# A fused decoder layer: low parts of the queries ahead of the context statistics, two weight loads behind the stacked queries

## The chip, the cores and the metric
The kernel runs on the eight cores of one Trainium2 chip. Each core takes 256 of the 512 tokens of one of four batches; the cores exchange nothing. The metric is the device time of one execution in microseconds, that of the slowest core. Times inside the kernel are counted from the core's first instruction.

## What is computed
One decoder layer: self attention with relative positions, cross attention to a context of 1,024 tokens with rotated keys, and a mixture of eight experts, with a layer norm after each. The first phase, which the change touches, works on these lines of the reference:

```python
# self attention, 16 heads of 16
Q = (q @ Wq + bq); K = (q @ Wk + bk); V = (q @ Wv + bv)
scores = jnp.einsum('bhid,bhjd->bhij', Q, K) / jnp.sqrt(jnp.asarray(d, q.dtype))
scores = scores + jnp.einsum('bhid,ijd->bhij', Q, rel_emb)
# cross attention, 16 heads of 64
ctx = layer_norm(context, ln_ctx_g, ln_ctx_b)
k, v = jnp.split(ctx @ Wkv, 2, axis=-1)
k = apply_rope(k, cos[None, None], sin[None, None])
```

## The kernel before
The order of all work is written out by hand, engine by engine, and semaphores carry the dependences; nothing is reordered by a planner. Each engine runs its own list strictly in order, so an instruction that waits holds up all that stands behind it on that engine. DMA transfers are issued by SP (most), ScalarE (the self attention's weights, at the start) and GpSimd.

To keep the accuracy of float32, operands are split into a high part (rounded) and a low part (the rest), and a product is made of three. For the self attention the three are stacked along the contraction: queries as (high, high, low) and keys as (high, low, high), 32 rows each. This needs rows on other partitions than they are made on, so the parts take a way through DMA.

- **Queries.** TensorE projects them (L593), ScalarE writes the high parts (L1025, two chunks), DVE the low parts (`query_rest`, L1242, two chunks), SP stores both to `scr_q` in device memory (L412, two transfers of 256 KB), waits for both to land and reads them back as `qst` (L421, six of 128 KB).
- **Keys.** The same with `high_keys` (L1028) and `key_rest` (L1237), but from `k_hl` straight to `kst` (L441, twelve transfers of 128 KB), queued on SP behind the `qst` loads. The relative products of the first two heads are stored (L432) between the ninth and the rest.
- **Context.** Four loads of 256 KB bring 1,024 context tokens into `c_in`. DVE takes the statistics of each (`context_stats`, L1251), then their mean and variance over all four (`layer_norm_stats`, L135 to L149). ScalarE normalises a pair of tiles at a time (L1043), TensorE turns it (`turn_context`, L623), DVE applies gain and shift (L1285), ScalarE (L1047) and DVE or GpSimd (L381) split it.
- **Weights of the cross attention, first half.** `stage_0[:, 0]` holds those of the keys, `stage_0[:, 1]` those of the values, 512 KB each. ScalarE rounds them (`split_weights`, L1039), GpSimd makes the low part for the keys (L481), DVE that for the values (`split_values_weights`, L1270).
- **Trigonometric table** `trig`, 384 KB: GpSimd negates one set of sines (L503), after which DVE may rotate keys (`rotate`, L1300 to L1302) and GpSimd adds the two halves (L510).

In the first phase TensorE's list is: projections, `turn_context(0)`, self values, `turn_context(1)`, cross keys of tile 0, relative product 0 (L691, the first that reads `qst`), first half of cross values of tile 0 (L644, the first that reads the value weights), relative product 1, second half of values 0, `turn_context(2)`, relative product 2, cross keys of tile 1 (which wait until `rotate(0)` has freed their bank), and so on until the first scores (L698). ScalarE's list around it is: rounding of key weights, normalising of pair 1, high parts of context pair 0, rounding of value weights, normalising of pair 2, copy of relative product 0 (L1092), high parts of pair 1. DVE's is: gain of pair 0, self values 0, low parts of context pair 0, gain of pair 1, low part of the value weights, `rotate(0)`, self values 1, gain of pair 2. Later phases (the loop over heads, cross attention, experts) depend on the end of this one and are not touched.

Of the kernel before, what the change touches and what calls it, by code (L numbers as in the profile page):

```python
# [59 lines left out]
CT = CS // P  # L60
# [97 lines left out]
def decoder_layer(nc, io, out, ctx):  # L158
# [37 lines left out]
    trig = m.sb("trig", [P, 3 * CT * XD // 2])  # L196
# [62 lines left out]
    w_in = [[m.sem(f"w{half}_{what}_in") for what in ("keys", "values")] for half in range(2)]  # L259
# [91 lines left out]
    def near(n):  # L351

        return 2 * P if n < H else 3 * P
# [44 lines left out]
    @block.sync  # L398
    def _(sp):

        sp.dma_start(x_t[:, 0], io["xT"][0]).then_inc(xq_in, 16)
        sp.dma_start(vectors[:], io["vectors"]).then_inc(vec_in, 16)
        sp.dma_start(x_t[:, 1], io["xT"][1]).then_inc(xk_in, 16)
        for i in range(CT // 2):
            src = io["ctx"].rearrange("(p i t) n -> i p t n", p=P, t=2)[i]
            sp.dma_start(c_in[:, 2 * i:2 * i + 2, :], src).then_inc(ctx_in[i], 16)
        sp.dma_start(stage_0[:, 0], io["xWkv"][0, 0]).then_inc(w_in[0][0], 16)


        for c in range(KC):  # L410
            sp.wait_ge(q_lo, c + 1)
            sp.dma_start(scr_q[:, c * P:(c + 1) * P, :].rearrange("t p n -> p t n"), q_hl[:, :, c, :].bitcast(F32)).then_inc(qscr_out, 16)  # L412
        sp.dma_start(stage_0[:, 1], io["xWkv"][0, 1]).then_inc(w_in[0][1], 16)
        sp.dma_start(trig[:], io["trig"]).then_inc(trig_in, 16)
        sp.wait_ge(qscr_out, 16 * KC)
        sp.wait_ge(q_zero, 1)
        for r, part_q in enumerate(PARTS_Q):
            for a in range(2):
                r0 = r * HP + a * DH
                src = scr_q[part_q].rearrange("(pr a d) n -> a d pr n", a=2, d=DH)[a]  # L420
                sp.dma_start(qst[r0:r0 + DH, :, a, :].bitcast(F32), src).then_inc(q_in, 16)  # L421


        def relative_out(mm):
            first = P if mm < H // 2 else 0
            last = RW if mm < R_PLACES else RDATA
            sp.wait_ge(r_done, 2 * mm + 2)
            if mm >= R_PLACES:
                read = mm - R_PLACES
                sp.wait_ge(b_in[read % 3], 16 * (read // 3 + 1))  # L430
            dst = scr_r[mm % R_PLACES, :, 0:P * RW].rearrange("h (i w) -> i h w", w=RW)[:, :, first:last]
            sp.dma_start(dst, r_sb[:, mm % 2, :, first:last]).then_inc(r_out[mm % 2], 16)  # L432


        sp.wait_ge(k_lo, KC)
        for r, part_k in enumerate(PARTS_K):
            if r == STACK - 1:
                relative_out(0)
            for j in range(P // HP):
                dst = kst[r * HP:(r + 1) * HP].rearrange("x (c j) n -> x j c n", j=P // HP)[:, j]  # L440
                sp.dma_start(dst.bitcast(F32), k_hl[j * HP:(j + 1) * HP, part_k].bitcast(F32)).then_inc(k_in, 16)  # L441
        for mm in range(NM):
            if mm + 1 < NM:
                relative_out(mm + 1)
            sp.wait_ge(r_out[mm % 2], 16 * (mm // 2 + 1))
            if mm >= 3:
                sp.wait_ge(ttr_done, 2 * (mm - 3) + 2)
            else:
                sp.wait_ge(tails_zero, 2)
            start = 2 * P if mm < H // 2 else P - 1  # L450
            src = scr_r[mm % R_PLACES, :, start:start + P * (RW - 1)].rearrange("h (i w) -> i h w", w=RW - 1)[:, :, 0:near(2 * mm)]
            sp.dma_start(bias[:, mm % 3, :, 0:near(2 * mm)], src).then_inc(b_in[mm % 3], 16)


        sp.wait_ge(ttr_done, N)
        sp.dma_start(w_q[:], io["xWq"]).then_inc(wq2_in, 16)

        sp.wait_ge(kk_mm, PIECES)
        sp.dma_start(xw_o[:], io["xWo"]).then_inc(wo2_in, 16)

        sp.wait_ge(pv2_mm, ND // 2)
        sp.dma_start(gate_and_bias[:], io["gate_and_bias"]).then_inc(gate_in, 16)
        sp.dma_start(shared_w[:], io["shared_w"]).then_inc(shared_in, 16)
        for t in range(QT):

            sp.wait_ge(norm_done, 3 * QT + t + 1)
            sp.dma_start(out[t * P:(t + 1) * P], normed[:, t, :]).then_inc(stored, 16)
        sp.wait_ge(stored, 16 * QT)
# [113 lines left out]
    def _(pe):  # L582
# [50 lines left out]
        def products(i, kv_, bank, done, chunks):  # L633

            half, t, _, _ = kv(i)
            pe.wait_ge(whi_done, KC * (2 * half + kv_ + 1))
            if kv_ == 0:
                pe.wait_ge(wlok_done, half + 1)
            else:
                pe.wait_ge(wlov_done, KC * (half + 1))  # L640
            pe.wait_ge(clo_done, (t // 2 + 1) if half == 0 else CT // 2)
            for c in chunks:
                for n, (a, w) in enumerate(((c_hi, w_hi), (c_lo, w_hi), (c_hi, w_lo))):
                    mm = pe.matmul(ps[:, bank, :], a[:, t, c, :], w[:, kv_, c, :], start=(c == n == 0), stop=(c == KC - 1 and n == 2))  # L644
            if c == KC - 1:
                mm.then_inc(done, 1)
# [367 lines left out]
    def _(act):  # L1014
# [44 lines left out]
        def values(i):  # L1059
            _, t, _, val = kv(i)  # L1060
            if i == CT:

                act.wait_ge(r_out[0], 16 * (NM // 2))
                act.wait_ge(r_out[1], 16 * (NM // 2))
            act.wait_ge(vv_mm, i + 1)
            act.copy(val[:, t, :], ps[:, values_bank(i), :]).then_inc(vv_done, 1)

        def high_key(i):
            _, t, (k_hi, _), _ = kv(i)
            if i == 0:  # L1070

                act.wait_ge(k_in, 16 * STACK * (P // HP))
                act.wait_ge(qscr_out, 16 * KC)
            act.wait_ge(kt_mm, i + 1)
            act.copy(k_hi[:, :, t * P:(t + 1) * P], ps[:, turned_bank(i), :].rearrange("p (h k) -> p h k", k=P)).then_inc(khi_done, 1)
# [156 lines left out]
    def _(dve):  # L1232
# [7 lines left out]
        def query_rest(c):  # L1240
            dve.wait_ge(q_hi, c + 1)
            dve.scalar_tensor_tensor(q_hl[:, 1, c, :], ps[:, PREP_Q[c], 0:NQ], bias_qk[:, 0, c:c + 1], q_hl[:, 0, c, :].bitcast(F32),  # L1242
                                     ALU.add, ALU.subtract).then_inc(q_lo, 1)
# [4 lines left out]
        def context_stats(i):  # L1248
            dve.wait_ge(ctx_in[i], 16)
            for t in range(2):  # L1250
                dve.bn_stats(c_stats[:, 2 * i + t, :], c_in[:, 2 * i + t, :]).then_inc(c_st, 1)  # L1251

        dve.wait_ge(vec_in, 16)
        context_stats(0)
        query_rest(0)
        query_rest(1)
        for i in range(1, CT // 2):
            context_stats(i)
        dve.wait_ge(c_st, CT)
        layer_norm_stats(dve, link, c_stats, CT, c_mean[:], c_var[:], c_work, cvar_done)  # L1260
# [348 lines left out]
```

## Time and profile before

| what | value |
| --- | --- |
| runs shown | 262.71, 273.35 and 261.35 us, median 262.71 |
| profiled execution | 260.26 us |
| its span on the slowest core (core 3) | 258.2 us |
| spans of the eight cores | 252.1 to 258.2 us |
| TensorE, DVE, ScalarE, GpSimd busy | 89%, 72%, 50%, 34% |

The profile is of one execution and, where no core is named, of core 3. A busy TensorE is not TensorE at its peak, since its instructions overlap and their ends are modelled. "Idle before" names what released an engine after it had stood. The chain of waits is followed back from the last instruction: at each step to what released it.

### The profile page before, as it was taken

The page shows a single profiled execution, that of the slowest core. Times are in us where ns is not written, and L with a number is a line of the kernel's source. Part 1 is how long each engine was busy: PE and PEld are TensorE (multiplying, and loading weights), DVE is VectorE, ACT ScalarE, POOL GpSimd, SP SyncE. Part 2 cuts the span into 40 slices and gives each one's busy share as a digit, 9 for nine tenths or more (in the row PEclk, how much of TensorE's full clock was granted, in tenths as well). Part 3 has the DMA queues.
Part 4 walks back from the last instruction along what each step waited for, and adds up shares of the span by engine and source line. Part 5 has one row for each costly group of instructions (what it writes and reads, how often), then busy time and mean ns, then how long its engine had stood idle before and what let it go on. Part 6 is the DMA issues. An engine that isn't in the chain of part 4 may idle for free.

```text
span 258.2 us, 5006 instructions; the slowest of 8 cores (252.1 to 258.2 us)
## 1 busy us (share of the span) xinstructions
PE 230.9 (89%) x1752; PEld 167.9 (65%) x1752; DVE 187.1 (72%) x393; ACT 128.1 (50%) x278; POOL 88.5 (34%) x94
## 2 busy tenths in 40 slices
PE   7728796989999899999989998999999998989980
PEld 6426583868777577787866565666666666867760
DVE  2368373668787888437669799999999868656654
ACT  1246554777788955533565343354453333013671
POOL 6145353310511302110364325186533236000550
PEclk9998799799999999999999999999999999999996
DMA  5999858896877640400000000437993000000001
GB/s 142 273 297 181 197 151 237 153 303 182 217 239 244 188 122 0 162 3 0 3 1 0 3 1 3 156 50 89 158 206 78 0 1 3 0 0 3 0 0 42
DMA packets 16184, 26.39 MB, mean 102 GB/s; under 512 B 1600, under 2 KB 12608, under 8 KB 15904
## 3 DMA queue, kind: packets, MB, share of 16 engines
q1 hardware_dynamic: 13376, 20.04, 28.3%
q0 software_dynamic: 2064, 4.98, 10.3%
q10 hardware_dynamic: 720, 1.05, 1.4%
q8 instruction: 14, 0.23, 0.4%
q14 instruction: 10, 0.08, 0.2%
HBM read 20.83 MB, written 6.55 MB: 106 GB/s over the span
## 4 chain that ended last, share of the span: by engine, by line
PE 68%; DMA 13%; DVE 7%; issue 5%; ACT 4%; POOL 2%; SPq 1%; DVEq 0%; ACTq 0%; POOLq 0%
PE ps L644 14%; PE ps L867 10%; PE ps L847 10%; PE ps L710 5%; DMA scratch_r<-r_sb 4%; PE ps L876 3%; DMA ctx_in<-in_ctx 3%; PE ps L895 3%; PE ps L673 3%; DMA qst<-scratch_q 3%; PE ps L810 3%; PE ps L724 3%; DMA scratch_q<-q_hl 2%; PE ps L954 2%; PE ps L970 2%
## 5 line engine op out<-in xcount | busy, mean ns | idle before, releaser
L1187 ACT ACTIVATE probs<-ps 128x512 f32<-128x512 f32 x64 | 35.7, 600 | 44.1 <-PE ps L847 44.1
L510 POOL TENSOR_TENSOR key<-rot_a,rot_b 128x512 f32<-128x512 f32 x16 | 21.0, 1310 | 82.4 <-DVE rot_b L1302 73.2
L1443 DVE TENSOR_SCALAR probs<-probs 128x512 f32<-128x512 f32 x64 | 42.1, 674 | 8.1 <-ACT probs L1187 7.9
L867 PE MATMUL ps<-probs,val 128*64 128x256 f32 x256 | 34.4, 391 | 0.0
L847 PE MATMUL ps<-q,k_h 64*128 64x256 f32 x256 | 31.3, 303 | 0.8 <-ACT probs L1187 0.8
L847 PEld LDWEIGHTS ps<-q,k_h 64*128 64x128 f32 x256 | 22.0, 185 | 11.8 <-issue 11.4
L644 PE MATMUL ps<-w_hi,c_hi 128*128 128x512 f32 x64 | 29.0, 453 | 0.2 <-DVE w_lo L1270 0.2
L560 POOL TENSOR_TENSOR acc_p<-acc_p,probs 128x512 f32<-128x512 f32 x15 | 19.3, 1289 | 25.9 <-DVE probs L1443 25.9
L1330 DVE CUSTOM_DVE_ANT_0 sc<-ps,bias 128x512 f32<-128x512 f32 x32 | 21.6, 682 | 6.9 <-PE ps L698 6.9
L644 PE MATMUL ps<-w_hi,c_lo 128*128 128x512 f32 x64 | 26.0, 406 | 0.0
L644 PE MATMUL ps<-w_lo,c_hi 128*128 128x512 f32 x64 | 25.7, 401 | 0.0
L1098 ACT ACTIVATE probs<-sc,neg_max 128x512 f32<-128x512 f32 x32 | 23.5, 734 | 3.3 <-DVE neg_max L1330 2.3
L1092 ACT COPY r_sb<-ps 128x256 f32<-128x256 f32 (+1 forms) x32 | 13.8, 432 | 16.9 <-PE ps L691 12.1
L710 PE MATMUL ps<-ident,probs 128*128 128x128 f32 x128 | 19.7, 276 | 2.6 <-DVE probs_t L1338 2.0
L1338 DVE COPY probs_t<-ps 128x512 f32<-128x512 f32 x21 | 14.4, 687 | 10.0 <-PE ps L710 10.0
L867 PEld LDWEIGHTS ps<-probs,val 128*64 128x64 f32 x256 | 15.9, 136 | 8.7
L710 PEld LDWEIGHTS ps<-ident,probs 128*128 128x128 f32 x128 | 14.7, 141 | 9.8 <-issue 6.3
L847 PE MATMUL ps<-q,k_l 64*128 64x256 f32 x128 | 18.1, 278 | 0.0
L691 PE MATMUL ps<-rel_x,qst 96*128 96x256 f32 (+1 forms) x32 | 12.7, 397 | 5.9 <-DMA qst<-scratch_q 3.0
L1428 DVE RECIPROCAL rec<-ps 128x128 f32<-128x128 f32 x16 | 15.2, 951 | 1.7 <-PE ps L876 1.7
L557 POOL TENSOR_TENSOR acc_p<-probs 128x512 f32<-128x512 f32 x8 | 10.5, 1310 | 13.8 <-DVE probs L1443 13.8
L393 POOL TENSOR_TENSOR result<-result,part 128x512 f32<-128x512 f32 x6 | 6.9, 1155 | 24.0 <-ACT part L1216 24.0
(178 smaller groups left out, 469.0 us busy)
## 6 DMA issues: line engine op xcount, KB each, us to landing
scratch_r<-r_sb SPq DMA_DIRECT2D x12, 384.0 KB, 3.0
bias<-scratch_r SPq DMA_DIRECT2D x8, 384.0 KB, 4.0
bias<-scratch_r SPq DMA_DIRECT2D x8, 256.0 KB, 4.1
kst<-k_hl SPq DMA_DIRECT2D x12, 128.0 KB, 5.0
moe_up<-in_upT POOLq DMA_DIRECT2D x4, 352.0 KB, 5.8
ctx_in<-in_ctx SPq DMA_DIRECT2D x4, 256.0 KB, 9.6
stage<-in_xWkv SPq DMA_DIRECT2D x2, 512.0 KB, 10.4
scratch_r<-r_sb SPq DMA_DIRECT2D x4, 256.0 KB, 3.5
```

Source lines behind the costliest of these rows:

```text
L510: pool.tensor_tensor(key[:, i % 2], rot_a[:].rearrange("p h a d -> p h (a d)"), rot_b[:].rearrange("p h a d -> p h (a d)"), ALU.add).then_ ...
L560: pool.tensor_tensor(acc_p[:, p % 2], acc_p[:, p % 2], probs_2[:, b % PROBS], ALU.add).then_inc(accp_done, 1)
L644: mm = pe.matmul(ps[:, bank, :], a[:, t, c, :], w[:, kv_, c, :], start=(c == n == 0), stop=(c == KC - 1 and n == 2))
L710: mm = pe.transpose(ps[:, PT_BANK, s * P:(s + 1) * P], probs_1[:, u % P1_RING, s * P:(s + 1) * P], ident[:])
L847: mm = pe.matmul(ps[:, (2 * d + a) % S_RING, kk * NQ:(kk + 1) * NQ], k_part[mine, pair, keys_at], q2[mine, p % 2, part_q, :], start=(n == ...
L867: mm = pe.matmul(ps[a * XD:(a + 1) * XD, XO_BANKS[p % 2], 0:NQ], val[:, 2 * j + kk, h * XD:(h + 1) * XD], probs_2[:, (2 * d + a) % PROBS, ...
L1098: act.activation(probs_1[:, n % P1_RING, :], sc[:, n % SC_RING, :], ACT.Exp, scale=-1.0, bias=neg_max[:, n:n + 1], accum_out=den[:, n:n + ...
L1187: act.activation(probs_2[:, b % PROBS], ps[:, b % S_RING, :], ACT.Exp, scale=XD ** -0.5).then_inc(exp2_done, 1)
L1330: dve.tensor_tensor_reduce(sc[:, n % SC_RING, :], ps[:, S_BANKS[n % 2], :], bias[:, mm % 3, n % 2, :], -DH ** -0.5, BIG, ALU.add, ALU.min, ...
L1338: dve.tensor_copy(probs_t[:, quad % 2, u % 4, :], ps[:, PT_BANK, :]).then_inc(pt_dve, 1)
L1428: dve.reciprocal(rec[:, cols], ps[:, bank, at + part_ * P:at + (part_ + 1) * P]).then_inc(rec_done, 1)
L1443: dve.tensor_scalar(probs_2[:, b % PROBS], probs_2[:, b % PROBS], CLIP_HI, CLIP_LO, ALU.min, ALU.max).then_inc(clip_done, 1)
```

## The change
On DVE, `query_rest(0)` and `query_rest(1)` now stand ahead of the statistics of the first context pair instead of behind them. On SP, the load of the value weights and that of the table are issued behind the six loads of the stacked queries instead of ahead of the wait for the stored queries. No transfer and no instruction is added or dropped.

```diff
@@ -410,8 +410,6 @@
         for c in range(KC):
             sp.wait_ge(q_lo, c + 1)
             sp.dma_start(scr_q[:, c * P:(c + 1) * P, :].rearrange("t p n -> p t n"), q_hl[:, :, c, :].bitcast(F32)).then_inc(qscr_out, 16)
-        sp.dma_start(stage_0[:, 1], io["xWkv"][0, 1]).then_inc(w_in[0][1], 16)
-        sp.dma_start(trig[:], io["trig"]).then_inc(trig_in, 16)
         sp.wait_ge(qscr_out, 16 * KC)
         sp.wait_ge(q_zero, 1)
         for r, part_q in enumerate(PARTS_Q):
@@ -419,6 +417,10 @@
                 r0 = r * HP + a * DH
                 src = scr_q[part_q].rearrange("(pr a d) n -> a d pr n", a=2, d=DH)[a]
                 sp.dma_start(qst[r0:r0 + DH, :, a, :].bitcast(F32), src).then_inc(q_in, 16)
+
+
+        sp.dma_start(stage_0[:, 1], io["xWkv"][0, 1]).then_inc(w_in[0][1], 16)
+        sp.dma_start(trig[:], io["trig"]).then_inc(trig_in, 16)
 
 
         def relative_out(mm):
@@ -1251,10 +1253,9 @@
                 dve.bn_stats(c_stats[:, 2 * i + t, :], c_in[:, 2 * i + t, :]).then_inc(c_st, 1)
 
         dve.wait_ge(vec_in, 16)
-        context_stats(0)
         query_rest(0)
         query_rest(1)
-        for i in range(1, CT // 2):
+        for i in range(CT // 2):
             context_stats(i)
         dve.wait_ge(c_st, CT)
         layer_norm_stats(dve, link, c_stats, CT, c_mean[:], c_var[:], c_work, cvar_done)
```

## Rows read from the trace of the kernel before

**Rows 1.** Spans and mean granted clock, by core.
```profile
core 3: 258.2 us, clock 0.972
core 4: 252.1 us, clock 0.984
```

**Rows 2.** Chain that ended last, whole span, by engine, from the page.
```profile
PE 68%; DMA 13%; DVE 7%; issue 5%; ACT 4%; POOL 2%; SPq 1%; DVEq 0%; ACTq 0%; POOLq 0%
```

**Rows 3.** The chain in order of time, core 3: start, us, what.
```profile
20.30 7.24 DMA qst<-scratch_q
...
31.38 1.79 PE ps L644 x6
...
38.03 5.19 DMA scratch_r<-r_sb
```

**Rows 4.** Timeline of TensorE: start, us, instruction; core 3 twice, then core 4.
```profile
27.59 0.38 PE L691 MATMUL ps<-rel_x,qst 96*128 96x256 f32 x1 [3.04 <-DMA qst<-scratch_q]
27.81 0.46 PE L644 MATMUL ps<-w_hi,c_hi 128*128 128x512 f32 x1
...
25.97 0.47 PE L644 MATMUL ps<-w_hi,c_hi 128*128 128x512 f32 x1 [0.76 <-DVE w_lo L1270]
```

**Rows 5.** Timelines of ScalarE, DVE and GpSimd, core 3.
```profile
7.60 0.48 ACT L1025 ACTIVATE q_hl<-ps,vectors 128x256 fp32r<-128x256 f32 x1 [0.32 <-PE ps L593]
21.60 1.04 ACT L1039 CAST w_hi<-stage 128x1024 fp32r<-128x1024 f32 x1
...
10.11 0.75 DVE L1251 BATCH_NORM_STATS2 c_stats<-ctx_in 128x6 f32<-128x256 f32 x2 [7.07 <-DMA ctx_in<-in_ctx]
10.78 0.86 DVE L1242 SCALAR_TENSOR_TENSOR q_hl<-ps,vectors,q_hl 128x256 fp32r<-128x256 f32 x2
24.10 1.22 DVE L1270 TENSOR_TENSOR w_lo<-stage,w_hi 128x1024 fp32r<-128x1024 f32 x1
...
23.73 0.88 POOL L503 TENSOR_SCALAR trig<-trig 128x256 f32<-128x256 f32 x1 [1.58 <-DMA trig<-in_trig]
```

**Rows 6.** Timeline of SP's queue, core 3: start and us of each issue.
```profile
4.70 0.78 SPq L407 DMA_DIRECT2D stage<-in_xWkv  x1
11.28 0.90 SPq L412 DMA_DIRECT2D scratch_q<-q_hl  x2
12.22 0.54 SPq L413 DMA_DIRECT2D stage<-in_xWkv  x1
12.80 1.10 SPq L414 DMA_DIRECT2D trig<-in_trig  x1
18.04 2.69 SPq L421 DMA_DIRECT2D qst<-scratch_q  x6
20.77 5.16 SPq L441 DMA_DIRECT2D kst<-k_hl  x8
```

**Rows 7.** Issues of 4.70, 11.28, 11.71, 12.22, 12.80, 18.04: last number us to landing.
```profile
stage<-in_xWkv SPq DMA_DIRECT2D x1, 512.0 KB, 11.6
scratch_q<-q_hl SPq DMA_DIRECT2D x1, 256.0 KB, 5.3
scratch_q<-q_hl SPq DMA_DIRECT2D x1, 256.0 KB, 6.3
stage<-in_xWkv SPq DMA_DIRECT2D x1, 512.0 KB, 9.2
trig<-in_trig SPq DMA_DIRECT2D x1, 384.0 KB, 10.8
qst<-scratch_q SPq DMA_DIRECT2D x1, 128.0 KB, 3.2
```

**Rows 8.** Windows, core 3: length, busy by engine, granted clock, DMA share, GB/s.
```profile
18.00:19.00 1.00, 0.09 (x1) 0.12 (x2) 0.30 (x1) 1.00 (x3) 0.00 (x0) 0.72 0.63 183
21.00:24.00 3.00, 3.00 (x15) 2.47 (x14) 2.42 (x5) 2.57 (x4) 1.42 (x2) 0.86 1.12 168
28.00:33.00 5.00, 5.00 (x18) 4.00 (x18) 0.99 (x2) 3.81 (x8) 1.28 (x1) 0.66 0.71 198
```

## The prediction, made blind

> **What bounds the kernel now.** I read the spans of the cores first, to know which core is timed, then the chain of waits, then the first 30 us engine by engine, last the landings of the single transfers and the load on the DMA engines. Core 3 is the slowest with 258.2 us and core 4 the fastest with 252.1 [rows 1]. The execution as a whole took 260.26 us, so 2.06 us lie around the span. Over the whole span the chain is 68% TensorE and 13% DMA [rows 2]. The edit touches only the first phase, and there DMA sets the pace. The chain goes through the second store of the projected queries, 6.3 us from its issue [rows 7], and the load of the stacked queries, 7.24 us from the last issue at 20.30 [rows 3]. At 27.59 TensorE stops waiting: it stood 3.04 us in front of the first relative product, and the first values product follows at 27.81 [rows 4]. Behind that TensorE works almost without a gap until the chain meets the next store at 38.03 [rows 3]. So what comes later at 27.81 comes later at the end, and the question is what ends last there after the edit.
>
> **DVE part.** The high parts of the queries are ready at about 8.08 (7.60 + 0.48), but DVE stands in the first context statistics until the context lands at 10.11 and makes the low parts at 10.78 to 11.64 [rows 5]. After the edit the second low part waits only for ScalarE: 8.08 + 0.43 = about 8.5, hence 3.1 us earlier. The statistics lose nothing: their first pair still starts at 10.11, since it waited for its data. The work moved ahead of it (0.86 us) lies in that idle time. Cost: nothing. If that cover were gone it would cost 0.86 us.
>
> **What the 3.1 us are worth.** SP can issue the query stores at about 8.2 and 8.6, where it did at 11.28 and 11.7 [rows 6]. But the keys' weights, issued at 4.70, landed 11.6 us later, at 16.3. The two query stores landed at 16.6 (11.28 + 5.3) and 18.0 (11.71 + 6.3) [rows 7]. The stores came in right behind a transfer issued 6.6 us before them, on the same queue. Had the data been held up only by the late issue, the store would have landed at some distance of its own from the issue, not 0.3 us behind the weights. I read that as a queue that works through its data in order, so an earlier issue puts the stores at the same place, behind the same 512 KB. I take 0 as the gain, with 0 and 3.1 us as its bounds.
>
> The Trainium skill ("DMA: Bandwidth & Descriptors", Queues, rings and completion order) says that each DMA engine consumes its descriptors in ring order, though completions need not be in order. By that rule the gain of the early issue is 0; without it, 3.1 us. That completions overtake is seen: the first stacked load, issued at 18.04, landed at 21.2, ahead of the table at 23.6 [rows 6, 7].
>
> **SP part.** Two issues move behind six. Before, the value weights (issued 12.22) landed at 12.22 + 9.2 = 21.4 and the table (12.80) at 23.6 [rows 6, 7]. Of the eight issues that are passed or pass, none is dropped. The six stacked loads are issued from 18.04 to 20.73 as soon as the query stores have landed. With an unchanged landing they keep these times; the weights then go out at 20.8 and the table at 21.3, and the twelve key transfers behind them, first issued at 20.77, start 0.54 + 1.10 = 1.64 us later. What needs them, the first scores, comes only after the relative store of 38.03 [rows 3], so this is covered; without that cover it would cost the 1.64 us.
>
> The bytes are the same, so I count the end of the whole group: weights, table, stacked loads. Before, it ended with the last stacked load at 27.5. The DMA engines were busy 1.12 of their time from 21 to 24 (packets overlap) but only 0.63 from 18 to 19 [rows 8]: the gap between a landed store and the first data of the loads, which weights and table partly filled. After the edit nothing is queued there. The gap from the last data of the stores to the first data of the loads is about 1.2 us (18.04 to just after 19). So the group ends at 27.5 + 1.2 = 28.7, now with the table. The weights end 2.2 us ahead of it (23.6 - 21.4 is the distance on the slowest DMA engine before), at 26.5. The stacked queries come at 28.7 less the time of weights and table, some 5.6 us (21.4 - 18.0 = 3.4, and 2.2), at about 23.1, before TensorE asks for them. The wait at the first relative product goes.
>
> **Where the stall goes.** The next thing late is the value weights. ScalarE rounds them in 1.04 us, DVE takes 1.22 us for their low part [rows 5], with two handoffs of about 0.1: 26.5 + 0.1 + 1.04 + 0.1 + 1.22 = 28.9. The first values product, which was at 27.81, starts at 28.9, **1.1 us later**. The latest landing that costs nothing is 27.81 - 2.46 = 25.35, 3.9 us later than now. Behind ScalarE's rounding wait the normalising of the third context pair and the first relative copy. They run beside DVE's low part, and TensorE's second relative product, which waits for the copy, stands behind the values product anyway. Behind DVE's low part wait the rotation and the second self values. The table lands at 28.7, GpSimd negates its sines in 0.88 us [rows 5], and the rotation starts at about 29.7. It is three DVE instructions over 1024 elements a partition together, about the size of the low part of the weights; with 1.5 us, an estimate from that 1.22, it ends at 31.2. TensorE asks for it at the second keys product, which started at 31.38 [rows 3] and now would at 32.5: covered by 1.3 us, and when that is gone each us costs one.
>
> **Sum.** Core 3: early issue 0, stacked queries earlier -3.04, value weights +3.04 + 1.1. Span 258.2 + 1.1 = 259.3, with 2.06 around it 261.4 us. Other cores were not bound by the stacked queries at all: on core 4 the first values product started at 25.97, when DVE had made the low weights [rows 4]. It would lose up to 2.9 us (28.9 - 25.97), but its span is 6.1 us short of core 3's [rows 1]. The median of the runs shown, 262.71, is 2.45 above the profiled one; I predict for it 262.71 + 1.1 = 263.8. The landing of the weights is my softest term. From below: all DMA engines as fast as the mean. 786 kB of stacked loads at the 168 GB/s of 21 to 24 [rows 8] are 4.7 us, from 19.0 to 23.7; to be in by 25.35 the 524 kB of the weights would need 318 GB/s, more than the windows here show, so the lower end is a cost of 0. From above: the weights need as long from issue to landing as the same transfer did before, 9.2 us: 20.8 + 9.2 = 30.0, a cost of 4.6.
>
> **Clock.** The granted clock averages 0.66 from 28 to 33 [rows 8]: (1 - 0.66) x 5 / 0.5 = 3.4 us at the lower of its two levels (1.2 of 2.4 GHz), begun soon after TensorE had idled 3.04 us. The new idle time (24.5 to 28.9, with one product in it) has the same length or more, so I expect one such stretch again and count no difference.
>
> **Rivals.**
> 1. *The early issue counts.* The stores land up to 3.1 us earlier because they go out earlier. Then weights at 23.4, values product possible at 25.8, or as on core 4: the stall shrinks by 2 us and with a shorter idle time the clock stays up, which saves at most half of the 3.4 us at the lower level, 1.7: with the 2 us that makes -3.7. For it: TensorE idle time is 3.04 us, so there is something to win. Against: 16.6 right behind 16.3. It gives 259.0.
> 2. *A lighter tail.* With weights and table gone from behind the stores, these complete faster. The second store landed 1.4 us after the first [rows 7], half of the pair's bytes; if that falls to the 0.3 between weights and first store, all moves 1.1 us forward and the change cancels: 262.7. For it: the DMA engines are loaded at that time. Against: data already queued was ahead of that load. The Trainium skill (same page, Latency and other measured facts) gives HBM access 0.2 us on average and 2 us under high load; by that, up to 1.8 us and 262.0.
> 3. *The value weights stall everything (slower).* At the first values product, once the weights land after 25.35, each us costs one, in order on ScalarE, DVE and TensorE. The 2% point, 5.3 us, is reached at 30.6. The 9.2 and 11.6 us that these 512 KB transfers took [rows 7] give 30.0 and 32.4, or +4.6 and +7.0 (267.3 and 269.7). Against: both were queued behind over 1 MB, now behind 768 KB at most.
> 4. *Hidden anyway:* weights by 25.4, nothing lost and nothing won since the values product takes up the old place: 262.7. Counted with rival 2.
>
> **How the numbers follow.** My forecast (0.5 to 2.5 us slower) has a chance of 0.48, its own range 263.2 to 265.2; rivals 2 and 4 together 0.25; rival 1 0.17; rival 3 0.10, of which half beyond 2%. The runs themselves differ by more than a us (261.35 and 262.71). Leaving out a tenth on each side gives 260.0 to 266.8. Two per cent is about what a measurement of this kernel can tell from no change. Over 2% faster (below 257.5) needs more than rival 1 gives: 0.05. Over 2% slower (above 268.0): 0.06. Within: 0.89. I lean to slower inside that band, 2 to 1.
>
> **What would show it.** Low parts at 7.4 to 8.6 and statistics unchanged; query stores issued near 8.2 but landing at 17 to 18 (rival 1: under 16); stacked queries in by 23 to 24.5, and TensorE's wait standing at the first values product, released by DVE's low weights; weights landing 25.5 to 27.5. If the weights land before 25.4 the forecast is wrong, as it is if relative products on the slowest core still wait for stacked queries, or if the first values product comes before 27.

## The result, and the profile after

The changed kernel takes 267.8 us (median of 4 runs, 264.85 to 268.12) against 262.03 before: ratio 1.021, 95% interval 1.011 to 1.031. A second measurement gave 264.94 against 261.17, ratio 1.015 (1.008 to 1.022). It is slower, by 1.5% to 2%, where the forecast was 0.4% and the range ended at 266.8. The 264.94 lies below that end as a time, but the kernel before was faster beside it too. In some executions, of every kernel here, the cores of a die run at a lower clock and the time is some per cent longer; the ratios here and below leave these out, so a ratio can differ from that of the medians beside it.

Profiled execution: 268.12 us. Spans of the cores, slowest and fastest, against [rows 1]:

```profile
core 6: 266.0 us, clock 0.952
core 7: 255.6 us, clock 0.977
```

The chain by engine hardly moves against [rows 2], 69% TensorE instead of 68%. What changes is which transfer stands in it:

```profile
PE 69%; DMA 12%; DVE 7%; issue 5%; ACT 4%; POOL 2%; SPq 1%; DVEq 0%; ACTq 0%; POOLq 0%
```

```profile
8.74 8.67 DMA scratch_q<-q_hl
...
20.16 9.89 DMA stage<-in_xWkv
...
46.65 6.41 DMA scratch_r<-r_sb
```

Against [rows 3] the load of the stacked queries (7.24 us) is gone from the chain, and 9.89 us of the value weights stand in its place. The store, issued earlier, takes 8.67 us to land where it took 6.3 [rows 7].

TensorE, core 6, against [rows 4]:

```profile
27.46 0.38 PE L693 MATMUL ps<-rel_x,qst 96*128 96x256 f32 x1 [0.81 <-DMA qst<-scratch_q]
32.75 0.76 PE L646 MATMUL ps<-w_hi,c_hi 128*128 128x512 f32 x1 [4.91 <-DVE w_lo L1271]
```

The wait at the first relative product shrank to 0.81 us, and 4.91 us stand in front of the first values product. ScalarE, DVE and GpSimd, core 6, against [rows 5]:

```profile
7.14 0.47 ACT L1027 ACTIVATE q_hl<-ps,vectors 128x256 fp32r<-128x256 f32 x1 [0.33 <-PE ps L595]
30.13 1.04 ACT L1041 CAST w_hi<-stage 128x1024 fp32r<-128x1024 f32 x1 [7.61 <-DMA stage<-in_xWkv]
...
7.65 0.48 DVE L1244 SCALAR_TENSOR_TENSOR q_hl<-ps,vectors,q_hl 128x256 fp32r<-128x256 f32 x1 [0.23 <-ACT q_hl L1027]
31.27 1.22 DVE L1271 TENSOR_TENSOR w_lo<-stage,w_hi 128x1024 fp32r<-128x1024 f32 x1 [5.14 <-ACT w_hi L1041]
...
32.00 1.22 POOL L505 TENSOR_SCALAR trig<-trig 128x256 f32<-128x256 f32 x1 [9.03 <-DMA trig<-in_trig]
```

SP's queue, and the landings of its issues at 4.50, 7.45, 20.16 and 20.64, against [rows 6, 7]:

```profile
4.50 2.33 SPq L407 DMA_DIRECT2D stage<-in_xWkv  x1
7.45 2.15 SPq L412 DMA_DIRECT2D scratch_q<-q_hl  x2
17.43 2.69 SPq L419 DMA_DIRECT2D qst<-scratch_q  x6
20.16 0.43 SPq L422 DMA_DIRECT2D stage<-in_xWkv  x1
20.64 0.43 SPq L423 DMA_DIRECT2D trig<-in_trig  x1
```

```profile
stage<-in_xWkv SPq DMA_DIRECT2D x1, 512.0 KB, 11.6
scratch_q<-q_hl SPq DMA_DIRECT2D x1, 256.0 KB, 9.1
stage<-in_xWkv SPq DMA_DIRECT2D x1, 512.0 KB, 9.9
trig<-in_trig SPq DMA_DIRECT2D x1, 384.0 KB, 11.3
```

The first store went out 3.8 us earlier than on core 3 before (7.45 against 11.28) and landed at 7.45 + 9.1 = 16.55, where it had landed at 16.6, again right behind the keys' weights (4.50 + 11.6 = 16.1). Between these two cores the queue eats the whole early issue. The value weights landed at 20.16 + 9.9 = 30.1.

Since every core is at another point of this, the means over the eight cores say more than one core. They are read from the same views, core by core, in us, of one profiled execution each; the last column is the granted clock from 28 to 40, mean of the cores.

| kernel | stores issued | loads issued | value weights landed | first relative product | first values product | clock |
| --- | --- | --- | --- | --- | --- | --- |
| before | 11.4 | 17.9 | 20.3 | 26.5 | 27.2 | 0.97 |
| changed | 8.1 | 17.2 | 27.8 | 25.9 | 30.5 | 0.77 |
| changed, second measurement | 8.6 | 17.2 | 28.8 | 26.4 | 31.5 | 0.74 |

The loads go out the moment the stores have landed: 0.7 us earlier for 3.3 us of earlier issue. The first relative product, the first that reads the stacked queries, starts 0.6 us earlier. The value weights arrive 7.5 us later, and the first values product starts 3.3 us later (28.6 to 33.1 by core, against 25.9 to 29.0).

The load on the DMA engines shows what became of the time. Core 6 before, then core 6 after (columns as in [rows 8]):

```profile
16.00:17.00 1.00, 0.00 (x0) 0.00 (x0) 0.93 (x6) 0.00 (x0) 0.94 (x2) 1.00 1.08 343
17.00:18.00 1.00, 0.00 (x0) 0.00 (x0) 0.96 (x4) 0.77 (x3) 0.53 (x3) 0.85 0.91 250
18.00:19.00 1.00, 0.00 (x0) 0.00 (x0) 0.93 (x4) 0.69 (x2) 0.00 (x0) 0.50 0.55 172
19.00:23.00 4.00, 3.22 (x10) 2.81 (x11) 2.18 (x5) 3.63 (x7) 2.35 (x2) 0.50 0.98 165
```

```profile
16.00:17.00 1.00, 0.00 (x0) 0.00 (x0) 0.93 (x5) 0.00 (x0) 0.94 (x2) 1.00 0.38 122
17.00:18.00 1.00, 0.00 (x0) 0.00 (x0) 0.96 (x4) 0.80 (x3) 0.50 (x3) 1.00 0.00 0
18.00:19.00 1.00, 0.00 (x0) 0.00 (x0) 0.93 (x4) 0.69 (x2) 0.00 (x0) 0.76 0.40 130
19.00:23.00 4.00, 3.26 (x10) 2.85 (x11) 2.18 (x5) 3.15 (x6) 2.35 (x1) 0.50 1.03 145
...
28.00:39.00 11.00, 6.25 (x18) 5.11 (x19) 4.17 (x7) 5.64 (x11) 3.73 (x3) 0.53 0.61 147
```

From 16 to 19 the engines moved 343 + 250 + 172 = 765 kB before and 122 + 0 + 130 = 252 kB after. That is 513 kB that were not moved, about the size of the value weights (524 kB); on the mean of the eight cores 771 kB became 235. From 19 to 23 the engines are busy again, with 1.03 of their time, yet move only 145 GB/s: the stacked loads have a low pace of their own, and what is issued behind them waits for it. They move in pieces of 1 KB, but the size of the pieces alone does not make them slow: the query stores move in pieces of 1 KB too, and while they ran on this core (15 to 16) the engines moved 333 GB/s, with 302 of 312 packets under 2 KB:

```profile
DMA packets 312, 0.33 MB, mean 333 GB/s; under 512 B 17, under 2 KB 302, under 8 KB 312
```

The loads differ from the stores in direction, and from the loads of the weights also in that each writes 16 partitions and not 128. No run took these apart.

### The profile page after: what moved, and what is told of

Its sections match the earlier page's. It is cut to its first block, busy times and chain, and to the rows that moved or that the text cites. A ratio compares the mean times of both kernels' runs of the same rounds, so it can differ in the third digit from the quotient of the medians.

```text
span 266.0 us, 5006 instructions; the slowest of 8 cores (255.6 to 266.0 us)
## 1 busy us (share of the span) xinstructions
PE 233.5 (88%) x1752; PEld 169.2 (64%) x1752; DVE 187.8 (71%) x393; ACT 127.3 (48%) x278; POOL 88.7 (33%) x94
## 3 DMA queue, kind: packets, MB, share of 16 engines
q1 hardware_dynamic: 13376, 20.04, 26.5%
## 4 chain that ended last, share of the span: by engine, by line
PE 69%; DMA 12%; DVE 7%; issue 5%; ACT 4%; POOL 2%; SPq 1%; DVEq 0%; ACTq 0%; POOLq 0%
PE ps L646 15%; PE ps L869 10%; PE ps L849 10%; DMA scratch_r<-r_sb 5%; PE ps L712 5%; DMA stage<-in_xWkv 4%; DMA scratch_q<-q_hl 3%; PE ps L878 3%; PE ps L897 3%; PE ps L726 3%; PE ps L812 3%; PE ps L675 2%; PE ps L956 2%; PE ps L700 2%; PE ps L972 2%
## 5 line engine op out<-in xcount | busy, mean ns | idle before, releaser
L849 PEld LDWEIGHTS ps<-q,k_h 64*128 64x128 f32 x256 | 21.9, 185 | 11.8 <-issue 11.4
L646 PE MATMUL ps<-w_hi,c_lo 128*128 128x512 f32 x64 | 26.4, 412 | 0.0
L646 PE MATMUL ps<-w_lo,c_hi 128*128 128x512 f32 x64 | 26.2, 409 | 0.0
L646 PEld LDWEIGHTS ps<-w_hi,c_hi 128*128 128x128 f32 x64 | 12.7, 199 | 8.8 <-issue 7.7
```

Source lines behind the costliest of these rows:

```text
L849: mm = pe.matmul(ps[:, (2 * d + a) % S_RING, kk * NQ:(kk + 1) * NQ], k_part[mine, pair, keys_at], q2[mine, p % 2, part_q, :], start=(n == ...
```

## The experiments

Ten measurements. The first four ran on one chip, the next three on another, the last three on the first again.

**One half alone.** DVE's part alone, SP as before:

```diff
-        context_stats(0)
         query_rest(0)
         query_rest(1)
-        for i in range(1, CT // 2):
+        for i in range(CT // 2):
```

> Only the DVE half of the change: low parts of the queries ahead of the first context statistics; SP's order as before. Theory (the queue works in order, the early issue is worth little; the weights' lateness is the whole loss): stored queries are issued near 8 us, land 0.5 to 1 us earlier than before (stacked loads issued near 17.2 instead of 17.9), value weights land by 19 to 23, first values product stays at 26 to 29; time within 1% of before, rather 0 to 1 us faster. Rival (the early stores push other loads back, context or weights, and that is the loss): 2% slower, like the full change.

Measured: ratio 1.003 (0.999 to 1.008). Stores issued at 8.9 on average, loads at 18.2, value weights landed at 19.1, first values product at 27.3. The time of the theory holds, its small gain does not: with weights and table queued behind the stores the loads went out no earlier than before (17.9), although the stores were issued 2.5 us earlier. The early low parts are worth nothing that shows.

SP's part alone:

```diff
-        sp.dma_start(stage_0[:, 1], io["xWkv"][0, 1]).then_inc(w_in[0][1], 16)
-        sp.dma_start(trig[:], io["trig"]).then_inc(trig_in, 16)
         sp.wait_ge(qscr_out, 16 * KC)
...
+        sp.dma_start(stage_0[:, 1], io["xWkv"][0, 1]).then_inc(w_in[0][1], 16)
+        sp.dma_start(trig[:], io["trig"]).then_inc(trig_in, 16)
```

> Only the SP half: value weights and table behind the six stacked loads; DVE as before. Theory: all of the loss is here. Stacked loads issued near 18, value weights land near 27 to 31, first values product at 30 to 33.5, released by DVE's low weights; 5 to 7 us slower than before (1.02 to 1.027). Rival (loss needs the DVE half too): within 1% of before.

Measured: ratio 1.025 (1.019 to 1.031). Loads issued at 17.6, value weights landed at 30.2, first values product at 33.0. The loss is all in this half. On its slowest core:

```profile
26.75 0.38 PE L693 MATMUL ps<-rel_x,qst 96*128 96x256 f32 x1 [0.41 <-DMA qst<-scratch_q]
31.86 0.77 PE L646 MATMUL ps<-w_hi,c_hi 128*128 128x512 f32 x1 [4.73 <-DVE w_lo L1272]
```

**Which of the two transfers.** The changed kernel with the table, or the weights, put back ahead of the wait:

```diff
+        sp.dma_start(trig[:], io["trig"]).then_inc(trig_in, 16)
         sp.wait_ge(qscr_out, 16 * KC)
...
         sp.dma_start(stage_0[:, 1], io["xWkv"][0, 1]).then_inc(w_in[0][1], 16)
-        sp.dma_start(trig[:], io["trig"]).then_inc(trig_in, 16)
```

```diff
+        sp.dma_start(stage_0[:, 1], io["xWkv"][0, 1]).then_inc(w_in[0][1], 16)
         sp.wait_ge(qscr_out, 16 * KC)
...
-        sp.dma_start(stage_0[:, 1], io["xWkv"][0, 1]).then_inc(w_in[0][1], 16)
         sp.dma_start(trig[:], io["trig"]).then_inc(trig_in, 16)
```

> The full change, but the table goes back ahead of the wait for the stores; only the value weights are behind the stacked loads. Theory (value weights are what TensorE waits for): weights land 25 to 29, table by 21, first values product still 2 to 4 us late, time 1.01 to 1.02 of before. Rival (the table is the bound, through the rotation that frees the keys' bank): within 1% of before.

> The full change, but the value weights go back ahead of the wait for the stores; only the table is behind the stacked loads. Theory: weights land near 19 to 21, first values product as before (25.5 to 28), the table near 25 to 28 and so before it is needed at about 31; time 0.99 to 1.005 of before. Rival (table is the bound): second keys product waits for the rotation, 1.01 to 1.02.

Measured: value weights behind, 1.017 (1.011 to 1.022), landed at 27.8, first values product at 30.5. Table behind, 0.996 (0.992 to 1.001), weights landed at 18.7, table at 27.3, first values product at 27.0. The value weights make the loss. The table may come 5 us later than before (27.3 against 22.3) at no cost. That is the cover that the prediction named for it.

**The clock.** The changed kernel measured again as a partner, and with 32 transposes of the identity where TensorE stands:

> The changed kernel again, as the partner of the next two: 1.02 to 1.027 of before, first values product at 28.5 to 33.

```diff
         relative(0)
+        for _ in range(32):
+            pe.transpose(ps[:, V_BANK, 0:P], ident[:], ident[:])
         values(0, (0,))
```

> The changed kernel with 32 additional transposes of the identity on TensorE between the first relative product and the first values product, where it stands waiting for the value weights; they write a bank that the values product then starts anew. Theory (part of the loss is the lower clock that follows the longer stall): weights and first values product as late as in the changed kernel, but fewer or no stretches at the lower clock from 28 to 39 us; 1 to 3 us faster than the changed kernel, still 2 to 4 us slower than before. Rival (the stall alone is the loss): same time as the changed kernel within 0.5 us.

Measured: 263.45 us with the transposes, ratio 1.011 (1.001 to 1.021), against 264.94 and 1.015 (1.008 to 1.022) without, itself below the expected 1.02 to 1.027. The granted clock from 28 to 40 is 1.00 on the mean of the cores instead of 0.74, with value weights (27.6) and first values product (30.5) still late. Core 3 without and core 2 with them, the slowest of each (columns as in [rows 8]):

```profile
28.00:39.00 11.00, 7.49 (x27) 6.24 (x28) 5.33 (x10) 6.01 (x12) 3.39 (x3) 0.69 0.61 145
```

```profile
28.00:39.00 11.00, 10.35 (x64) 8.81 (x62) 8.05 (x16) 7.89 (x17) 6.24 (x5) 1.00 0.75 194
```

So the stretch at the lower of TensorE's two levels (1.2 and 2.4 GHz) follows from the stall and can be filled away. That it costs time is not shown: the medians differ by 1.5 us, but the intervals overlap, and the weights landed 1.2 us earlier in this run by themselves. On core 6 the transposes also outlasted the wait: weights at 26.5, first values product only at 30.5.

**Is it the place in the queue?** DVE early, SP's wait as before, but the keys' weights issued behind the stores:

```diff
-        sp.dma_start(stage_0[:, 0], io["xWkv"][0, 0]).then_inc(w_in[0][0], 16)
         for c in range(KC):
             sp.wait_ge(q_lo, c + 1)
             sp.dma_start(scr_q[...], q_hl[...]).then_inc(qscr_out, 16)
+        sp.dma_start(stage_0[:, 0], io["xWkv"][0, 0]).then_inc(w_in[0][0], 16)
         sp.dma_start(stage_0[:, 1], io["xWkv"][0, 1]).then_inc(w_in[0][1], 16)
```

> DVE half of the change, value weights and table ahead of the stacked loads as before, but the keys' weights are issued behind the two query stores instead of ahead of them. Theory (the queue works in order, so what stands ahead in it decides, not the time of issue): stores land 1 to 2 us earlier, near 15 to 16.5, stacked loads issued near 16, keys' weights land near 17 to 18, just in time for ScalarE at 18.7; first relative product at 24.5 to 26; 0 to 1.5 us faster than before. Rival (place in the queue does not matter, completion of writes to device memory does): stores land at 17 to 18 as ever, time as before or slower by the later keys' weights.

Measured: ratio 0.995 (0.990 to 1.001). Stores issued at 8.7 and loads at 16.9, against 8.9 and 18.2 with the keys' weights ahead (first experiment, other chip). Nearly the same time of issue, 512 KB fewer ahead, 1.3 us earlier: the place in the queue decides. The keys' weights landed at 18.2, 1.4 us later than there. The first relative product came at 26.3, later than the expected 24.5 to 26 and hardly earlier than before (26.5): the loads went out 1.1 us earlier than before and landed no earlier, 26.2 on average in both. The time's gain is within the noise. The slowest core's queue:

```profile
7.44 1.07 SPq L411 DMA_DIRECT2D scratch_q<-q_hl  x2
8.55 1.12 SPq L412 DMA_DIRECT2D stage<-in_xWkv  x1
9.72 0.65 SPq L413 DMA_DIRECT2D stage<-in_xWkv  x1
10.41 0.64 SPq L414 DMA_DIRECT2D trig<-in_trig  x1
16.68 2.69 SPq L421 DMA_DIRECT2D qst<-scratch_q  x6
```

**Another queue.** The changed kernel with value weights and table issued by GpSimd, behind its work on the relative table:

```diff
+        pool.dma_start(stage_0[:, 1], io["xWkv"][0, 1]).then_inc(w_in[0][1], 16)
+        pool.dma_start(trig[:], io["trig"]).then_inc(trig_in, 16)
         split_keys_weights(0)
```

> The changed kernel, but value weights and table are issued by GpSimd, on its own DMA queue, behind the preparation of the relative table (near 16 us), so that nothing of SP's queue stands ahead of them. Theory (being behind 768 KB on one queue made them late): weights land 19 to 23, table 21 to 25, beside the stacked loads; first values product 26 to 29, time 0.99 to 1.01 of before. Rival (the DMA engines as a whole are the limit): weights land at 25 or later and the loss stays, 1.01 to 1.02.

Measured: ratio 1.010 (1.004 to 1.017). The weights landed at 23.8, 4.0 us earlier than in the changed kernel, and yet the first values product came at 29.3: now the stacked queries are late again, first relative product at 29.0 on average against 25.9. Slowest core:

```profile
17.04 0.79 POOL L501 DMA_DIRECT2D stage<-in_xWkv  x1
...
29.15 0.58 PE L693 MATMUL ps<-rel_x,qst 96*128 96x256 f32 x1 [2.95 <-DMA qst<-scratch_q]
29.53 0.63 PE L646 MATMUL ps<-w_hi,c_hi 128*128 128x512 f32 x1
```

Neither theory as written: the weights came between the 19 to 23 of the first and the 25 of the rival, the first values product later than the first one's 26 to 29, and the ratio lies where the two ranges meet. GpSimd issued them only at 17.0, too late to fill the gap (264 kB from 16 to 19 on core 1 of the changed kernel, 210 here), and then the two queues share the same DMA engines: what the one wins the other loses. The Trainium skill says the same ("DMA: Bandwidth & Descriptors", Rules for kernel authors): spreading transfers over issuing engines saves issue time, not bandwidth, since all run on the same 16 DMA engines. Here the trace agrees, with 4.0 us won on one transfer and 3.1 lost on the other.

**The pace of the stacked loads.** The changed kernel with three of the six stacked loads; it leaves out the queries of the odd heads:

```diff
-            for a in range(2):
+            for a in range(1):
...
-        pe.wait_ge(q_in, 16 * 2 * STACK)
+        pe.wait_ge(q_in, 16 * STACK)
```

> The changed kernel with only three of the six stacked loads (the even heads'; the odd heads' queries are left at zero, so half of the self attention's scores are left out). Theory (the stacked loads' own slow pace, about 130 to 150 GB/s in pieces of 1 KB, is what stands ahead of the value weights): stacked loads are in 2.5 to 4 us earlier, value weights, issued 1.3 us earlier, land near 24 to 26, 3 to 4.5 us earlier than in the changed kernel, first values product at 27 to 28.5. Rival (the value weights' lateness comes from load on the DMA engines by other transfers): they land no more than 2 us earlier.

Measured: value weights landed at 24.9 on average (22.6 to 26.2), 2.9 us earlier than in the changed kernel and 3.9 than in its second measurement; first values product at 27.7; ratio 1.000 (0.996 to 1.004). 393 kB less ahead of the weights bought 2.9 us, which is 136 GB/s. That is the low pace seen from 19 to 23, and not that of the weights themselves. The last stacked load landed at 22.7 instead of 25.7. The issue of the weights moved by 1.3 us only, so the rest lies in the queue. The stacked loads' pace is what the weights waited for; the lower end of the expected 3 to 4.5 us was missed by 0.1 against the one measurement and met against the other. That the time came back to that of before fits a first values product at 27.7, though the key transfers queued behind also profit from the bytes left out.

**The two better orders together:** keys' and value weights behind the stores and ahead of the wait, only the table behind the loads, low parts early.

> Both arrangements that looked better, together: low parts early on DVE; keys' and value weights issued behind the query stores and ahead of the wait, only the table behind the stacked loads. Theory: stores land near 16 to 16.5, stacked loads issued near 16.5, both weights in by 18 to 21, table by 25 to 27; first values product 25 to 27.5; 0.985 to 0.997 of before. Rival (the start of the phase is bound by the context's statistics and DVE's low weights anyway): no different from before within 0.5%.

Measured: ratio 1.000 (0.996 to 1.004), 261.18 against 260.83. Every landing came as expected: loads issued at 16.3, value weights in at 19.8, table at 25.6, first values product at 26.5, 0.7 us earlier than before. This kernel and the one with only the table behind ran on the same chip and differ only in the place of the keys' weights; its loads go out 1.2 to 1.3 us earlier (16.3 against 17.5), which is the 1.3 us found above once more. The time misses the expected 0.985 to 0.997 and does not move, as the rival had it. TensorE on its slowest core:

```profile
25.70 0.28 PE L691 MATMUL ps<-rel_x,qst 96*128 96x256 f32 x1
26.89 0.47 PE L644 MATMUL ps<-w_hi,c_hi 128*128 128x512 f32 x1 [0.90 <-DVE w_lo L1269]
```

It waits for no transfer there any more, only 0.90 us for DVE's low part of the weights, which stands behind the context's work (0.7 to 0.9 us on the eight cores). So the start of the phase is bound by the context's work and not by the queries once the queue is in good order, and no arrangement tried here beats the kernel before by more than the measurement can tell.

## Why the prediction was wrong

- **DVE part: right.** The second low part is made at 7.65 to 8.13 instead of 8.5. The statistics still wait for their data, and what ScalarE needs from them to normalise the context is ready at 18.0 on average in both kernels. Alone this half is worth nothing (1.003, 0.999 to 1.008).
- **The early issue is worth 0: right in the main.** The first store landed 0.45 us behind the keys' weights (0.3 before), and taking those weights from ahead of it moved the loads by 1.3 us. Of 3.3 us of earlier issue 0.7 came through, of the size of rival 2 (a lighter tail, 1.1). Whether it is that tail is not settled: with late stores and weights behind the loads the loads went out 0.4 us earlier (17.55 against 17.94), with early stores and weights ahead of the loads not at all, but in these two runs the keys' weights landed 0.5 and 1.0 us later than before (16.3 and 16.8 against 15.8).
- **The group ends 1.2 us later: this is the step that failed,** the term of the sum for the gap. It put the end of weights, table and stacked loads at 27.5 + 1.2 = 28.7, and from that the value weights at 26.5. Measured, the last of the group landed at 26.2 on average before and the table at 30.0 after, 3.7 us later (31.9 on core 6). The gap was not 1.2 us with a share of 0.63 in it, but three windows with shares of 0.38, 0.00 and 0.40, 513 kB of lost transfer. I read the gap where weights and table were filling it and took what I saw left for all of it. In the gap these two had cost the group next to nothing; behind the loads they cost their own time, 917 kB at the 320 GB/s of the row in the last section, 2.9 us by estimate.
- **The stacked queries come at about 23.1: wrong, by the same misreading.** I took 5.6 us off the arrival of the loads, the distance between the landings of stores, weights and table, as though these two ran ahead of the loads until 23.6. But a landing shows only when the last piece is in. On core 3 of the kernel before, of all their 256 pieces (3 and 4 KB) only 7 moved from 20 to 23; the rest of the traffic was already of 1 KB pieces:

```profile
DMA packets 499, 0.47 MB, mean 156 GB/s; under 512 B 56, under 2 KB 492, under 8 KB 499
```

  Weights and table had run in the gap while SP waited for the stores to land, and had delayed the loads hardly at all. So the loads gained little by their going: the first relative product came at 25.9, on core 6 at 27.5.
- **Value weights at 26.5 on the slowest core: 30.1** (27.8 on average). The two terms behind them were right: ScalarE 1.04 and DVE 1.22 us, and the latest harmless landing, about 25.4. 30.1 - 25.35 gives +4.8; the first values product came 32.75 - 27.81 = 4.9 us later on the slowest core. The lower end of the range needed 318 GB/s, which I took for out of reach; core 6 moved 320 GB/s from 24 to 27. The weights were late there all the same, since the last six of their 128 pieces started only from 27.2 to 28.9, one after another: such a tail was no term of mine.
- **Clock: wrong.** I expected one stretch as before. The mean from 28 to 40 fell from 0.97 to 0.77; on core 6 it is 0.53 from 28 to 39. Filling the stall kept it at 1.00, with 1.5 us between the medians, not settled by the intervals.
- **Rival 3 is what happened,** with its place (the first values product), its price per us and nearly its lower figure (weights 9.2 us after issue, 30.0; measured 9.9 us, 30.1). That the two landings agree to 0.1 us is in part luck: the issue came 0.6 us earlier than assumed (20.16 for 20.8) and the transfer took 0.7 us longer. I gave it 0.10 because the queue would hold only 768 KB ahead of the weights instead of over 1 MB. Bytes were the wrong measure: those 768 KB go at 130 to 145 GB/s, what ran from 16 to 18 before had gone at 250 to 343.
- **Rival 1** (the early issue counts) is out.
- **The other cores.** I counted core 4 out as too fast to matter. But cores change places: core 6, the slowest after, had been in the middle before (span 256.3, first values product at 27.3) and lost 5.4 us there.

The stall explains 4.9 of the 7.8 us by which the profiled spans differ (266.0 and 258.2). The chain shows where the rest is added. Core 3 before and core 6 after, at the sixth store of the relative products and at the self attention's first product with its values:

```profile
48.86 6.22 DMA scratch_r<-r_sb
58.33 1.00 PE ps L724 x32
```

```profile
54.94 7.14 DMA scratch_r<-r_sb
66.12 1.09 PE ps L726 x32
```

The store is issued 6.1 us later, the product starts 7.8 us later, and nothing is added behind it. So 1.2 us are lost between the first values product and the store, and whatever the lower clock costs on core 6 up to 39 lies in them; 0.9 us are lost in the store itself and 0.8 behind it. Why that store takes longer stays open.

## What to carry to other kernels

A gap in a queue's traffic is only seen as a gap where nothing fills it: before moving a transfer away, ask what would have been moved in that time by another, and count the bytes of those windows, not the share that is left. Price what stands ahead in a queue by its own pace (the stacked loads went at less than half the rate of weights and table), not by its bytes. And do not read from a late landing that a transfer filled the queue until then: look at what moved. A transfer that is not on the path may still be in its best place, if that place is the wait of another.

## What the runs showed of the hardware

Issuing the stores 2.5 to 3.3 us earlier on a busy queue moved their landing by 0.7 us at most, while taking 512 KB from ahead of them moved it by 1.3 us. The stacked loads, in pieces of 1 KB to 16 partitions, kept the DMA engines busy (share 1.03) at 145 GB/s, while a window mostly of the value weights and the table, in pieces of 4 and 3 KB to 128 partitions, moved 320 GB/s with a share of 0.94:

```profile
24.00:27.00 3.00, 2.65 (x11) 1.95 (x9) 0.99 (x2) 0.00 (x0) 0.00 (x0) 0.78 0.94 320
```

(core 6 of the changed kernel; the row for the stacked loads is that of 19 to 23 above). Stores in pieces of 1 KB moved 333 GB/s, so the difference is not the size of the pieces alone.
